# An int8 feed-forward kernel: other addresses for the first matmul's weight buffers, a reordered start of the second matmul, and w1 tiles loaded from ScalarE's DMA queue

## The edit

The w1 staging buffers (bf16) and two of the four transposed slots move from batch 4's to batch 5's area, and the f32 buffer of w2 becomes two halves in the areas of batches 4 and 5; with that GpSimd rounds the first w1 tiles after the quantisation of batch 5 rather than after ramp maxima and a store. The transposes of w1 run one tile further ahead, and all w1 loads from tile 8 on are issued by ScalarE, between its gelus. The row of w2 scales, which went through DRAM, is made by eight f32 matmuls against the identity and a copy by ScalarE. The last group is cut into two halves of 512 tokens. The first block of the second matmul has its odd h parts scaled by VectorE (and one by ScalarE) instead of GpSimd, rounds the parts in another order, and makes both products into bank 0 first.

```diff
--- before.py
+++ after.py
@@ -80,7 +80,6 @@
     x2_dram = nc.dram_tensor("x2_spill", (NB, T, D), F32).ap()
-    sw2_dram = nc.dram_tensor("sw2_row", (NC, P), F32).ap()
@@ -139,13 +138,16 @@
         W1F = [words(X[4] + i * D, D) for i in range(2)]
-        W1B = [words(X[4] + 2048 + i * 512, 512).bitcast(BF16) for i in range(2)]
+        W1B = [words(X[5] + i * 512, 512).bitcast(BF16) for i in range(2)]
         W1S = [words(a, 512).bitcast(BF16).rearrange("p (c i) -> p c i", c=NC)
-               for a in (X[4] + 3072, X[4] + 3584, X[6], X[6] + 512)]
-        W2F = words(X[5], I)
+               for a in (X[5] + 1024, X[5] + 1536, X[6], X[6] + 512)]
+        W2F = arena[:, X[4] + 2048:X[4] + 2048 + 2 * XS].rearrange("p (a s) -> p a s", a=2)[:, :, 0:2048]
         HF = [words(a, 1024).rearrange("p (i s) -> p i s", i=4) for a in (E_W, E_W + 1024, E_W + 2048, X[6] + 1024)]
         U2, E5 = words(X[6], 512), words(X[6] + 512, 512)
-        HF0 = [words(X[5] + i * 1024, 1024).rearrange("p (i s) -> p i s", i=4) for i in range(4)]
+        HF0 = [words(a, 1024).rearrange("p (i s) -> p i s", i=4)
+               for a in (X[4] + 2048, X[4] + 3072, X[5] + 2048, X[5] + 3072)]
         W2B = [words(X[6] + 1024 + i * 512, 512).bitcast(F16) for i in range(2)]
@@ -248,6 +250,7 @@
                       (0, 2), (1, 2), (2, 2), (3, 2), (0, 3), (1, 3), (2, 3), (3, 3))
+        G_ALL = RAMP_GELU + NG * (NI - G0) + 1
         H_ST_ALL = 2 * 16 * G0 + 16 * (NI - G0)
@@ -334,27 +337,29 @@
-                for tb in range(NTB - 1):
+                def load_w1(j, slot):
+                    sp.wait_ge(w1_b, j - G0 - 1)
+                    sp.dma_start(W1F[slot], w1[bass.ds(j * P, P), :]).then_inc(w1_ld[slot], 16)
+                def load_w2(r):
+                    ge(sp, w2_b, 4 * r)
+                    sp.dma_start(W2F, w2[bass.ds(r * P, P), :].rearrange("p (a s) -> p a s", a=2)).then_inc(w2_ld, 16)
+                for tb in range(NTB - 2):
                     store_ramp(tb, tb % 4)
...
                             sp.dma_start(W1F[m % 2], w1[m * P:(m + 1) * P, :]).then_inc(w1_ld[m % 2], 16)
-                sp.wait_ge(w1_b, 1)
-                sp.dma_start(W1F[0], w1[6 * P:7 * P, :]).then_inc(w1_ld[0], 16)
+                transpose_w1(0, 0, 0)
+                store_ramp(6, 2)
+                load_w1(6, 0)
+                transpose_w1(1, 1, 1)
+                load_w1(7, 1)
+                store_ramp(7, 3)
+                sp.wait_ge(h_st[1], 2 * 16 * G0)
                 sp.wait_ge(h_st[2], 2 * 16 * G0)
                 sp.wait_ge(h_max, G0 * (NTB - 1))
-                sp.dma_start(W2F, w2[0:P, :]).then_inc(w2_ld, 16)
-                transpose_w1(0, 0, 0)
-                store_ramp(7, 3)
-                transpose_w1(1, 1, 1)
-                def load_w1(j, slot):
-                    sp.wait_ge(w1_b, j - G0 - 1)
-                    sp.dma_start(W1F[slot], w1[bass.ds(j * P, P), :]).then_inc(w1_ld[slot], 16)
-                def load_w2(r):
-                    sp.wait_ge(w2_b, 4 * r)
-                    sp.dma_start(W2F, w2[bass.ds(r * P, P), :]).then_inc(w2_ld, 16)
+                load_w2(0)
@@ -364,11 +369,12 @@
                     j = G0 * q + jj
-                    load_w1(j + 3, (jj + 3) % 2)
+                    if first and jj == 0:
+                        transpose_w1(2, 2, 0)
                     for tg in range(NG):
...
                         if tg == 0:
-                            transpose_w1(G0 * (q - 1) + jj + 2, (jj + 2) % G0, jj % 2)
+                            transpose_w1(G0 * (q - 1) + jj + 3, (jj + 3) % G0, (jj + 1) % 2)
                         if first and tg in (1, 2):
@@ -387,29 +393,23 @@
                     turn_dma(1, jj)
-                with sp.Fori(2, NQ - 1) as q:
-                    for jj in range(G0):
-                        turn_dma(q, jj)
                 sp.wait_ge(h_st[3], 2 * 16 * G0)
...
                              ).then_inc(brow_ld, 16)
-                load_w1(NI - 1, 1)
+                with sp.Fori(2, NQ - 1) as q:
+                    for jj in range(G0):
+                        turn_dma(q, jj)
                 for n, (jj, tg) in enumerate(LAST_ORDER):
-                    store_h(G0 * LAST_Q + jj, tg, NG * (NI - 2 * G0) + n, n % 4)
+                    store_h(G0 * LAST_Q + jj, tg, NG * (NI - 2 * G0) + n + (n == 15), n % 4)
                     if n == 0:
-                        transpose_w1(NI - G0 - 2, 2, 0)
+                        transpose_w1(NI - G0 - 1, 3, 1)
                     if n == 1:
...
                             load_h_part(0, q8)
-                    if n == 2:
-                        transpose_w1(NI - G0 - 1, 3, 1)
-                        sp.wait_ge(w2_inv, NC)
-                        sp.dma_start(sw2_dram.rearrange("c p -> p c"), sw2[:, :],
-                                     allow_slow_non_contiguous=True).then_inc(sw2_st, 16)
                     if 3 <= n < 7:
@@ -422,20 +422,13 @@
                         load_h_part(0, 7)
-                    if n == 9:
-                        sp.wait_ge(sw2_st, 16)
-                        sp.dma_start(SROW, sw2_dram.rearrange("(a c) p -> a (c p)", a=1).to_broadcast([P, D])
-                                     ).then_inc(srow_ld, 16)
-                for s in h_st:
-                    sp.wait_ge(s, H_ST_ALL)
                 sp.wait_ge(x2_st, 16 * 7)
                 sp.wait_ge(x2_st7, 16)
-                sp.wait_ge(h_max, RAMP_GELU + NG * (NI - G0))
...
-                    sp.wait_ge(hq_ready, q8 + 1 if isinstance(B, int) and B == 1 and q8 < 4 else 8 * B + q8 - 3)
+                    sp.wait_ge(hq_ready, (1, 5, 5, 6)[q8] if isinstance(B, int) and B == 1 and q8 < 4 else 8 * B + q8 - 3)
                     load_h_part(B, q8)
@@ -451,6 +444,8 @@
                 for tt in range(2):
+                    sp.wait_ge(h_st[tt], H_ST_ALL)
+                    sp.wait_ge(h_max, G_ALL - 4 + tt)
                     load_x2(0, tt)
@@ -577,15 +572,16 @@
                     pool.sem_inc(pool_steps, 1)
-                    round_weights(W2B[slot], W2F[:, k * D:(k + 1) * D], iw2, w2_b)
-                pool.wait_ge(h_st[1], 2 * 16 * G0)
-                pool.wait_ge(h_max, 6 * G0)
+                    round_weights(W2B[slot], W2F[:, k // 2, (k % 2) * D:(k % 2 + 1) * D], iw2, w2_b)
+                pool.wait_ge(qb_ready, 6 * NT)
                 round_w1(0, 0, 0, 0)
...
                 def turn_pool(q, jj):
-                    round_w1(G0 * (q - 1) + jj + 2, jj % 2, (jj + 2) % G0, 2 * (q - 1) + jj // 2 + 1)
+                    if isinstance(q, int) and jj == 0:
+                        round_w1(2, 0, 2, 1)
+                    round_w1(G0 * (q - 1) + jj + 3, (jj + 1) % 2, (jj + 3) % G0, 2 * (q - 1) + (jj + 1) // 2 + 1)
                     if isinstance(q, int):
@@ -599,20 +595,12 @@
                 own.leave(NQ - 3)
-                round_w1(NI - G0 - 2, 0, 2, (NI - G0) // 2 - 1)
                 round_w1(NI - G0 - 1, 1, 3, (NI - G0) // 2 - 1)
...
                 nc.gpsimd.partition_all_reduce(hms, hmr, P, RMAX).then_inc(hmr_ready, 1)
-                pool.wait_ge(h_coef, 1)
-                for q8 in (1, 3, 5, 7):
-                    pool.wait_ge(*h_part_ld(0, q8))
-                    nc.gpsimd.tensor_scalar(h_part(0, q8), h_part(0, q8), ish, MAGIC, ALU.mult, ALU.add
-                                            ).then_inc(hn0_pool, 1)
@@ -781,6 +769,16 @@
+                def last_gelu():
+                    for h in range(2):
+                        act.wait_ge(mm1, G_ALL - 1 + h)
+                        act.wait_ge(h_st[3], H_ST_ALL - 16)
+                        act.wait_ge(h_max, G_ALL - 5)
+                        apart()
+                        nc.scalar.activation(HST[3][:, h * 512:(h + 1) * 512], bank(2 + h), ACT.Gelu,
+                                             scale=sc1[:, G0 + 3:G0 + 4], bias=b1c[:, NI - 1:NI]).then_inc(gelu, 1)
                 def group_gelu(j, jj, g, slot, stored):
@@ -790,13 +788,24 @@
+                def load_w1(j, slot):
+                    act.wait_ge(w1_b, j - G0 - 1)
+                    act.dma_start(W1F[slot], w1[bass.ds(j * P, P), :]).then_inc(w1_ld[slot], 16)
                 with act.Fori(1, NQ - 1) as q:
...
                             group_gelu(j, jj, NG * (j - G0) + tg_, tg_, j - G0)
-                for n, (jj, tg_) in enumerate(LAST_ORDER):
+                            if tg_ == 1:
+                                load_w1(j + 4, jj % 2)
+                for n, (jj, tg_) in enumerate(LAST_ORDER[:15]):
                     group_gelu(G0 * LAST_Q + jj, jj, NG * (NI - 2 * G0) + n, n % 4, G0 * (LAST_Q - 1) + n // 4)
+                    if n == 8:
+                        act.wait_ge(sw2_row, 1)
+                        nc.scalar.activation(SROW.rearrange("p (a s) -> p a s", a=2), psum[:, 4:6, :], ACT.Copy
+                                             ).then_inc(srow_raw, 1)
+                last_gelu()
@@ -811,12 +820,12 @@
```

(93 more changed lines are left out.)

## The program it belongs to

```python
def quant_per_tensor(x):            # one scale for the whole tensor
    scale = max(max(abs(x)) / 127, 1e-8)
    return clip(round(x / scale), -127, 127), scale
def quant_per_channel(w):           # one scale for each row of w
    scale = maximum(max(abs(w), axis=1) / 127, 1e-8)
    return clip(round(w / scale[:, None]), -127, 127), scale
def dyn_quant_linear(x, w, b):
    qx, sx = quant_per_tensor(x)
    qw, sw = quant_per_channel(w)
    return (qx @ qw.T) * (sx * sw) + b
# x, ctx: (8, 512, 1024); w1: (4096, 1024); w2: (1024, 4096)
x = x + tanh(g_xattn) * wkv(time_decay, time_first, layernorm(x), ctx)
h = gelu(dyn_quant_linear(layernorm(x), w1, b1))
out = x + tanh(g_ffn) * dyn_quant_linear(h, w2, b2)
```

## The kernel as it stood

| what | value |
|---|---|
| time, median of 3 runs | 1295.49 us (1295.36 to 1296.55) |
| profiled execution, time and span | 1295.74 us, 1293.9 us |
| busy PE, DVE, ACT, POOL | 1056.5, 968.8, 623.6, 401.9 us |
| ramp ends, first group starts | 455.8, 471.75 us |
| PE busy in 472 to 490 us, granted clock | 18.00 us, 0.86 |
| PE busy in 600 to 780 us, granted clock | 180.00 us, 1.00 |
| PE busy in 822 to 848 us, granted clock | 20.43 us, 0.87 |
| last group's matmuls end | 872.86 us |
| PE busy in 881 to 903 us, granted clock | 5.78 us, 0.50 |
| share of the DMA engines in 500 to 520 us | 1.04 |

### One profiled run, no edit

One profiled execution on the slowest core, in us unless ns is written; L12 is line 12 of the kernel. 1 busy time (PEld: TensorE's weight loads), 2 busy tenths in 40 slices (PEclk: granted clock), 3 DMA queues, 4 the chain that ended last, 5 costly groups with the idle time before them and its releaser, 6 DMA issues.

```text
span 1293.9 us, 17063 instructions
## 1 busy us (share of the span) xinstructions
PE 1056.5 (82%) x4897; PEld 541.0 (42%) x4897; DVE 968.8 (75%) x1258; ACT 623.6 (48%) x751; POOL 401.9 (31%) x356
## 2 busy tenths in 40 slices
PE   2655555556439959999999999892999999999998
PEld 1444444434325524444444444340444444444443
DVE  5999999999987835566465564567788888777783
ACT  3576677667468813333333333232453543543540
POOL 3554555455420023442232332213021221221221
PEclk9955555555559979999999999895999999999999
DMA  7224432451112469999989888993676866866752
GB/s 260 107 104 181 182 143 101 158 195 65 66 65 95 138 213 259 282 274 288 266 267 279 244 263 262 243 311 114 235 254 245 291 244 248 291 240 251 292 201 97
DMA packets 183279, 268.86 MB, mean 208 GB/s; under 512 B 71328, under 2 KB 136912, under 8 KB 182224
## 3 DMA queue, kind: packets, MB, share of 16 engines
q1 hardware_dynamic: 183248, 268.50, 63.4%
HBM read 152.07 MB, written 100.67 MB: 195 GB/s over the span
## 4 chain that ended last, share of the span: by engine, by line
PE 56%; DVE 21%; issue 12%; DMA 5%; POOL 2%; SPq 2%; ACT 1%; DVEq 1%; POOLq 0%; ACTq 0%
PE psum L1386 26%; PE psum L1372 21%; DVE arena L856 10%; PE psum L1346 4%; PE psum L1399 4%; DVE mx L934 2%; DMA arena<-in_L_ffn_w_dram 2%; DMA arena<-arena 2%; DVE bns L879 2%; DVE arena L861 1%; PE psum L1291 1%; DVE am L1081 1%; DVE arena L868 1%; POOL arena L504 1%; SPq L334 1%
## 5 line engine op out<-in xcount | busy, mean ns | idle before, releaser
L1372 PE MATMUL psum<-arena 128*128 128x512 bf16 x1792 | 392.5, 382 | 22.9 <-DMA arena<-arena 20.0
L1386 PE MATMUL psum<-arena 128*128 128x512 f16 x1536 | 335.4, 380 | 0.0
L1291 PE MATMUL psum<-identf,arena 128*128 128x128 f32 x769 | 194.2, 424 | 172.1 <-DVE arena L861 80.9
L1372 PEld LDWEIGHTS psum<-arena 128*128 128x128 bf16 x1792 | 176.0, 98 | 239.4 <-issue 22.7
L789 ACT ACTIVATE arena<-psum,cols,sc 128x1024 f32<-128x1024 f32 x112 | 135.0, 1205 | 280.9 <-PE psum L1372 258.3
L1093 DVE TENSOR_REDUCE hmax<-arena 128x1024 f32 (+1 forms) x112 | 135.0, 1217 | 137.4 <-ACT arena L789 137.2
L1291 PEld LDWEIGHTS psum<-identf,arena 128*128 128x128 f32 x769 | 144.2, 218 | 221.8 <-DVE arena L861 99.3
L1386 PEld LDWEIGHTS psum<-arena 128*128 128x128 f16 x1536 | 150.6, 98 | 182.6 <-issue 1.9
L804 ACT ACTIVATE arena<-arena,one 128x1024 f32<-128x1024 f32 x124 | 151.7, 1240 | 91.4 <-DMA arena<-h_spill 83.1
L619 POOL TENSOR_TENSOR arena<-arena 128x1024 f32<-128x1024 f32 x32 | 86.7, 2724 | 294.0 <-DMA arena<-x_spill 293.9
L856 DVE TENSOR_TENSOR_SCAN arena<-dec,psum 128x512 f32<-128x512 f32 x128 | 148.7, 1205 | 0.0
(11 more groups left out here) (118 smaller groups left out, 964.4 us busy)
## 6 DMA issues: line engine op xcount, KB each, us to landing
arena<-h_spill SPq DMA_DIRECT2D x128, 512.0 KB, 4.8
h_spill<-arena SPq DMA_DIRECT2D x112, 512.0 KB, 4.3
arena<-in_ctx_dram SPq DMA_DIRECT2D x16, 1024.0 KB, 11.4
x_spill<-arena SPq DMA_DIRECT2D x8, 2048.0 KB, 6.6
arena<-in_L_ffn_w_dram SPq DMA_DIRECT2D x32, 512.0 KB, 5.5
arena<-in_L_ffn_w_dram SPq DMA_DIRECT2D x8, 2048.0 KB, 9.1
arena<-x_spill SPq DMA_DIRECT2D x32, 512.0 KB, 5.6
out_dram<-arena SPq DMA_DIRECT2D x32, 512.0 KB, 2.7
```

The costliest lines, as they stand in the source:

```text
L1291: last = nc.tensor.transpose(dst(i), src(i), ident)
L1372: last = nc.tensor.matmul(bank(2 * (slot % 2) + h), W1S[jj][:, c, :], xqT(2 * tg_ + h)[:, c, :], start=(c == 0), stop=(c == NC - 1))
L1386: last = nc.tensor.matmul(bank(k), lhs[:, i, :], rhs[:, i, :], start=(i == 0 and not onto), stop=(i == KH - 1), skip_group_check=onto)
```

## A guess before measuring

TensorE was taken as the bound, with only its waits and the low clock in them to win. Seam 10, last quarter 6, VectorE's backlog 4 and second matmul 9 sum to 29 us: 1266 us, 8 in 10 between 1255 and 1279.

## On the chip

New time over old: 0.9844, so faster.

The changed kernel takes 1275.29 us (1274.99 to 1277.41), against 1296.02 us for the kernel before on the same chip: ratio 0.9844, 95% interval 0.9827 to 0.9861, about 20 us less. The profiled execution took 1275.33 us, its span is 1273.5 us.

The account below looks back on a forecast made before the run.

Parts of the forecast that it names:

- The early start of the groups: Ramp to first matmul's groups: first w1 transpose lands near 458 instead of 471.7 us; net 10 us after new stalls.
- First seam: Ramp to first matmul's groups: earlier w1 rounding gives 13 us, and about 2.5 us of low clock with it.
- with another address for the buffers w1 is rounded as soon as it is scaled: First seam: GpSimd rounds the first w1 tile once scaled, not at 458.87 us; its transpose lands near 458.
- The new addresses' price: First seam: w2 buffer waits for the store of h tile 6; 5 us charged for new stalls.
- Late w2 tiles: After the first group: first w2 tile comes about 16 us later instead of 9, holding VectorE before the group maxima.
- Last groups: First matmul's last quarter: w1 waits, low clock and a store go, scale-row matmuls cost 3 us; net 6 us.
- The eight scale-row matmuls: Last quarter of the first matmul: they cost 3 us, counted against what the removed waits and store give.
- VectorE's tail: End of first matmul: without the slow scale store w2 transposes come earlier and VectorE's backlog shrinks; 4 us.
- First block: Second matmul's start: VectorE scales three h parts, ScalarE one, TensorE gets 32 matmuls meanwhile; 9 us.
- ACT's queue: w1 load issue takes 0.4 to 0.8 us of ScalarE's 2.2 us free per group; nothing expected of it alone.
- The way to a slower kernel: VectorE waits for late w2 and w1 tiles; TensorE loses 4 us in each of six looped turns; about 1300 us; slower 0.04.
- the other three: Terms beside the first seam: last quarter 6 us, VectorE's backlog 4 us, second matmul's start 9 us.

## Looking back

### Why the prediction was right in its range and wrong in a part

The prediction said 1266 us, 29 us less; 20 us came. The main causes of those 20 us, by undoing one part at a time: the first block of the second matmul with VectorE scaling the odd h parts and the extra product moved forward (9 us slower with both put back as before), and the w2 scale row made on TensorE instead of stored through SP's queue (8 to 10 us slower with the 4 KB store put back beside it). In the last groups 5.7 us of TensorE's waits for w1 are gone. They stayed away with the 4 KB store put back and with the w1 loads on SP's queue again, which leaves the transposes' lead of one more tile; that lead was not undone by itself. The early start of the groups, which was to be the largest item, brought nothing.

- **First seam, forecast 15.5 us with the clock, 10.7 came.** The step "with another address for the buffers w1 is rounded as soon as it is scaled" failed. The scale was ready at 449.15 us and the rounding began at 456.23. In both kernels GpSimd's first ordinary operation after the all-reduce is preceded by a configuration instruction of its queue and 7 us without work:

```profile
L499 POOLq MODIFY_POOL_CONFIG  x2: 11/11/11, 449.4 to 449.4; - x2
```

  In the kernel before the same line reads 451.8, right behind the scale (451.44), and its rounding began at 458.87. By the kernel's order that instruction stands behind the waits that the new addresses remove, so these were not binding. What moved was the scale, which VectorE was given to do earlier (2.3 us), and the transpose, which landed 3.3 us after its issue instead of 9.4 (before, the 2 MB w2 load had been issued just ahead of it). With a tiny operation put right behind the all-reduce, that operation took the 7.07 us at 376 to 384 us instead, the rounding began at 449.81, and the kernel was 6 to 7 us faster. The Trainium skill, "GPSIMD Engine Reference", section "2.1 Instruction dispatch", says that the first call to a freshly loaded kernel additionally costs about 6 us with no visible instruction, measured from MODIFY_POOL_CONFIG. The traces have such a gap, of 6.8 to 7.1 us; that it is a load of code they do not show. In the kernel before a gap of 8.8 us stood in front of GpSimd's scalings of h (configuration at 881.5, first scaling at 890.37), and the new first block avoids it: with that block put back as before, the scalings again began 6.9 us after the scale, and TensorE waited 18.3 us for rounded h instead of 6.6.
- **The new addresses' price, forecast 5 us, was 11.7.** The step that failed is this term of the sum. Late w2 tiles were named, rightly: with the first three w2 loads cut to an eighth, the loads came 27 us apart, TensorE had no wait for a gelu left, and the kernel took 1262.5 us. The size was not right, nor the route. The forecast had VectorE held by a w2 tile and late for the maxima of the groups. But of 42.3 us that ScalarE waited for a free buffer of h, a store of h ended 34.8 and a maximum 7.5: either the store stood in SP's queue behind the transposes of a w2 tile that was not yet rounded, or it went behind a 2 MB load and took 8 to 13 us to land instead of 4.3. How the loss divides between the two is open, as the short loads lift both. At first one w2 tile goes through for every two w1 tiles, that is for eight groups of 3.45 us, 27.6 us; the full loads were issued 33.1 and 33.3 us apart. The first three stretches of eight groups took 30.7, 33.9 and 32.2 us, against 27.6, 27.6 and 29.9 before: 3.1 + 6.3 + 2.3 = 11.7 us. In the kernel before TensorE began 10 us later and the first w2 load 6.5 us earlier (461.71 against 468.25), which hid the chain of w2 tiles until the third stretch. I looked at the start of the chain and added a delay; I should have compared its period with TensorE's.
- **Last groups, forecast 6 us, 8.0 came** (from +1.0 at group 24 to -7.0 at the last gelu). The eight scale-row matmuls cost 1.8 us, not 3: one gap between gelus is 5.24 instead of 3.45.
- **VectorE's tail, forecast 4 us, 4.2 came**, and the reason was right: with the old store put back VectorE resumed 7.9 us later and ended 7.9 us later, 2.5 of them already at the last gelu. The Trainium skill, "DMA: Bandwidth & Descriptors", section "Why small descriptors are slow (HBM only)", lays such cost on a fixed overhead of every packet and descriptor. The runs agree in kind: 4 KB in 4-byte pieces took 14.5 us to land and cost 8 to 10 us.
- **First block, forecast 9 us, 9.2 came.** ScalarE's copy of the first product within PSUM, which the next products start from, was 11.2 us behind the reciprocal of the scale, instead of 23.0; 13 had been assumed. With the block put back as before, the kernel was 9 us slower.
- **ACT's queue, forecast nothing, nothing came.** With the w1 loads back on SP the ratio was 0.9839 against 0.9844, intervals overlapping. The Trainium skill, "DMA: Bandwidth & Descriptors", section "Issuing engines are not separate DMA queues", says that all issuers end on the same 16 DMA engines and that several save only issue time; this agrees, and the first w2 load took 9.7 us with all on SP and 11.2 us with w1 beside it.
- The way to a slower kernel, stalls in each of the looped turns, did not come: from group 24 to 90 the kernels take 227.5 us before and 227.8 after. The stalls stayed in the first 24 groups, where three w2 tiles follow each other closely.

So the time fell into the range although its largest term, 10 us net at the first seam, was worth nothing; the other three, forecast 19 us in all, came to 21.4.

What stays open beside the two routes: how the 8.0 us of the last groups divide. The store put back alone ended the last gelu 2.5 us later; the lead of w1 and the split last group were not undone.

### What to carry to other kernels

A seam that is started earlier gains only if the slower chain behind it starts earlier too: compare the cycle of each single-buffered chain (load, reduce, round, transpose, load again) with the consumer's time for the same amount, 33 against 27.6 us here. And look at what stands in one queue with that chain: here stores that freed ScalarE's buffers stood behind its transposes and its loads. Before the addresses of buffers are rearranged to lift a wait, see in the trace when the semaphore was really given; a queue's configuration instruction 7 us ahead of the first operation tells of another cost. And a store of a few KB in 4-byte pieces in a shared queue can cost more than the matmuls that replace it, 8 to 10 us against 1.8.

### What the hardware showed that I had not expected

- GpSimd stood about 7 us between the configuration instruction and its first ordinary operation after partition_all_reduce (6.8, 7.1 and 7.2 us, once 8.8): at once where that operation was there, at 376 us with nobody waiting, and on the critical path where it came later.
- One transpose behind a 2 MB load in SP's queue held the queue for 8.6 us, and for 9.5 us (538.13) behind the next; with the load cut to an eighth, the transpose in the same place took 2.0 us (499.02) and 2.7 us (526.81). In the kernel before, without w1 loads from ScalarE, it was 5.1 us (509.40) and 7.0 us (539.10).
- The two 512 KB stores issued right behind a 2 MB load took 12.2 and 12.9 us to land, and 5.6 and 5.9 us behind a load of an eighth.
- All eight f32 scale-row products with a broadcast operand took 1.8 us of TensorE's time (one gap between gelus 5.24 us instead of 3.45).
